# Attention scores from a two-part float32r split, two heads at a time, in place of a three-part bfloat16 split

## What was changed

The three bfloat16 parts become two float32r parts ("hi", "lo"), and three products of parts (hi hi, hi lo, lo hi) stand on 48 partitions. Two heads stand side by side in the stacks, one from partition 0, one from partition 64. Pass A fills two banks with two heads' scores, and one VectorE operation reduces both. The shift no longer goes through TensorE and ScalarE: VectorE transposes it in blocks of 32x32, and eight transfers bring it into the stack. Pass A runs 12 fills further ahead. The values are read where they lie, without a copy by step, and the loops over steps are written out. One row is appended to the context, a copy of the last, so that the key counts are even. In the second pass each of the two matmuls of a pair waits for the exponential that frees its own bank.

```diff
-Q_PARTS = [0, 0, 0, 1, 1, 2]
-K_PARTS = [0, 1, 2, 0, 1, 0]
+FILLS = 2 * QT * KC
+LEAD = 12
+TURN = 3
+Q_PARTS = ["hi", "hi", "lo"]
+K_PARTS = ["hi", "lo", "hi"]
+A_SHARE = [3, 2, 3, 2, 3, 2, 3, 2, 3, 2, 3, 2, 2]
...
+        def keys(s, p, i, k0, n, rows=ROWS):
+            return k_stack[64 * i:64 * i + rows, s // NC % 2, p, k0:k0 + n]
+        def queries(s, p, i, q0, n, rows=ROWS):
+            return q_stack[64 * i:64 * i + rows, s % NC, p, q0:q0 + n]
+        def b_bank(e):
+            return ps_b[:, e % 3, :]
...
+            def stage_shift(s, p):
+                sp.wait_ge(shift_turned, 2 * s + p + 1)
+                for i in range(2):
+                    rows = slice(64 * i + PARTS, 64 * i + ROWS)
+                    dst = q_stack[rows, s % NC, p, :].bitcast(F32).rearrange("r (t b x) -> r t b x", t=QT, b=P // 32)
+                    for b in range(P // 32):
+                        at_ = 32 * b + 2 * QT * i
+                        sp.dma_start(dst[:, :, b, :], shift_t[p][at_:at_ + 2 * QT, :]).then_inc(shift_staged[p], 16)
...
+            def maximum(a):
+                s, p, t, j = fill_at(a)
+                dve.wait_ge(a_filled, a + 1)
+                banks = ps_a[:, 2 * (a % 2):2 * (a % 2) + 2, 0:KPW[j]]
+                nc.vector.reduce_max(piece_max[:, p, :, t, j], banks, axis=AX.X).then_inc(a_reduced, 1)
...
+            def fill_a(a):
+                s, p, t, j = fill_at(a)
...
+                wait(pe, a_reduced, a - 1)
+                for i in range(2):
+                    last = mm(ps_a[:, 2 * (a % 2) + i, 0:KPW[j]], queries(s, p, i, t * P, P, PARTS),
+                              keys(s, p, i, KP0[j], KPW[j], PARTS), start=True, stop=True)
+                last.then_inc(a_filled, 1)
+            def scores(s, k, p):
+                e = EXPS * s + HG * k + 2 * p
+                if k == 0:
+                    pe.wait_ge(shift_staged[p], 8 * 16 * (s + 1))
+                w = min(P, NKP - P * k)
+                for i in range(2):
+                    wait(pe, exp_done, e + i - 2)
+                    mm(b_bank(e + i)[0:w, :], keys(s, p, i, k * P, w), queries(s, p, i, 0, QC),
+                       start=True, stop=True).then_inc(b_filled, 1)
...
+            def step(s):
+                a = FILLS * (s + 1) + LEAD
+                last = s == STEPS - 1
                 for k in range(KT):
+                    n = min(A_SHARE[k], max(NFILLS - a, 0))
+                    scores(s, k, 0)
+                    if n:
+                        fill_a(a)
...
+                    scores(s, k, 1)
+                    for f in range(1, n):
+                        fill_a(a + f)
+                    if k:
+                        probs_times_v(s, k - 1)
+                    elif s:
+                        probs_times_v(s - 1, KT - 1)
```

More of the change, by code:

```diff
@@ L48 @@
 KC = 4
[L49 to L52, removed]
+NKP = NK + 1
+KP0 = [400 * j for j in range(KC)]
+KPW = [400] * (KC - 1) + [NKP - 400 * (KC - 1)]
+PARTS = 3 * D
+ROWS = PARTS + 2
 VW = 32
@@ L59 @@
 ROUTE_W = 2 * (E + 2)
-FILLS = QT * HG * KC + HG
 EXPS = KT * HG
-Q_PARTS = [0, 0, 0, 1, 1, 2]
-K_PARTS = [0, 1, 2, 0, 1, 0]
[L68 to L85, removed]
+FILLS = 2 * QT * KC
+NFILLS = STEPS * FILLS
+LEAD = 12
[3 more added lines that the diff above has]
+A_SHARE = [3, 2, 3, 2, 3, 2, 3, 2, 3, 2, 3, 2, 2]
+assert sum(A_SHARE) == FILLS
 V_EARLY = 8
-ONES_EARLY = 6
-LATER = ([("v", k) for k in range(V_EARLY, KT)]
-         + [(kind, 2 * c + a) for c in range(1, NC) for kind in "xq" for a in range(2)]
+LATER = ([(kind, 2 + a) for kind in "xq" for a in range(2)]
+         + [("v", k) for k in range(V_EARLY, KT)]
+         + [(kind, 2 * c + a) for c in range(2, NC) for kind in "xq" for a in range(2)]
          + [("k", KC + j) for j in range(KC)])
-LN_AT = {10: ("norm", 2), 20: ("stats", 3), 30: ("norm", 3)}
+LN_AT = {2: ("norm", 2), 6: ("stats", 3), 10: ("norm", 3)}
 COST = {"v": 2, "x": 2, "q": 4, "k": 3}
+FIRST_K, LAST_K = ("k", KC - 1), ("k", 2 * KC - 1)
 def projection_order():
@@ L109, in projection_order @@
     out += [("p", what) for what in (("k", 0), ("x", 0), ("x", 1), ("k", 1), ("q", 0), ("q", 1), ("k", 2), ("k", 3))]
-    out += [("split", ("k", KC - 1)), ("mid", ("k", KC - 1)), ("split", ("q", 1)), ("stats", 1), ("stats", 2), ("norm", 1)]
+    out += [("split", FIRST_K), ("split", ("q", 1)), ("stats", 1), ("stats", 2), ("norm", 1)]
     out += [("p", ("v", k)) for k in range(V_EARLY)]
-    later, due, spent = list(LATER), [], 0
-    for f in range(FILLS):
+    later, spent, total = list(LATER), 0, sum(COST[k] for k, _ in LATER)
+    for f in range(FILLS + LEAD):
         if f in LN_AT:
             out.append(LN_AT[f])
-        kind, u, j = A_FILLS[f]
-        if later and (kind == "shift" or len(later) > 1 and spent * FILLS <= f * sum(COST[k] for k, _ in LATER)):
+        while later and spent * FILLS <= f * total:
             what = later.pop(0)
@@ L121, in projection_order @@
             out.append(("p", what))
-            if what[0] == "q" and what[1] % 2:
+            if what[0] == "q" and what[1] % 2 or what == LAST_K:
                 out.append(("split", what))
-                due.append((f + 8, what))
         out.append(("a", f))
[L126 to L130, removed]
+    assert not later
     return out
@@ L262, in flamingo_block @@
         rstd1 = sb("rstd1", [P, 16])
-        piece_max = sb("piece_max", [P, HG * QT, KC])
-        neg_max = sb("neg_max", [P, HG * QT])
-        shift = sb("shift_parts", [P, HG * QT, 2], BF16)
+        piece_max = sb("piece_max", [P, 2, 2, QT, KC])
+        neg_max = sb("neg_max", [P, 2, 2 * QT])
+        shift = [sb(f"shift_parts{p}", [P, 32]) for p in range(2)]
+        shift_t = [sb(f"shift_turned{p}", [P, 32]) for p in range(2)]
         rden = sb("rden", [P, QT, H])
@@ L323, in flamingo_block, with fill_at @@
         d_filled, combined, stored = sem("d_filled"), sem("combined"), [sem(f"stored{t}") for t in range(QT)]
[L326 to L332, removed]
-        def out_at(s):
[L335 to L347, removed]
+        def keys(s, p, i, k0, n, rows=ROWS):
+            return k_stack[64 * i:64 * i + rows, s // NC % 2, p, k0:k0 + n]
+        def queries(s, p, i, q0, n, rows=ROWS):
+            return q_stack[64 * i:64 * i + rows, s % NC, p, q0:q0 + n]
+        def fill_at(a):
+            s, r = a // FILLS, a % FILLS
+            return s, r // (QT * KC), r // KC % QT, r % KC
+        def out_at(s):
+            return big[:, s * QC:(s + 1) * QC]
+        def b_bank(e):
+            return ps_b[:, e % 3, :]
         def consumer(what):
@@ L357, in parts_of @@
             if kind == "q":
[L358 to L367, removed]
+                cols = slice(n // 2 * QC, (n // 2 + 1) * QC)
+                return q_hi[:, :, cols], q_lo[:, :, cols]
+            return k_hi[:, n // KC, :], k_lo[:, n // KC, :]
         block = ctx.enter_context(nc.Block())
@@ L390, in _, with stage_k @@
                 sp.dma_start(x_in[:, QT * c:QT * (c + 1), :], x_chunks[c]).then_inc(x_loaded[c], 16)
-            def stage_k(g, parts=(0, 1, 2)):
-                if parts[0] == 0:
-                    wait(sp, k_staged, 6 * 16 * g)
+            def stage_k(g, parts=("hi", "lo")):
                 for part in parts:
[L399 to L404, removed]
@@ L408, in stage_q @@
+                    for r in range(3):
+                        for i in range(2):
+                            if K_PARTS[r] == part:
+                                dst = k_stack[64 * i + D * r:64 * i + D * (r + 1), g % 2, :, :].bitcast(F32)
+                                sp.dma_start(dst, src[32 * i:32 * i + 32, :]).then_inc(k_staged[g % 2], 16)
+            def stage_q(s, parts=("hi", "lo")):
                 g, c = s // NC, s % NC
-                if parts[0] == 0:
-                    wait(sp, q_staged[s % 2], 6 * 16 * (s // 2))
@@ L419, in stage_v @@
-            def stage_v(s):
-                g = s // NC
-                wait(sp, v_staged[s % 2], 16 * (s // 2))
-                sp.dma_start(v_grp[s % 2][:, :], v_mem[:, g * VG:(g + 1) * VG]).then_inc(v_staged[s % 2], 16)
-            for part in range(3):
+                    if part == "hi":
+                        wait(sp, q_staged[s % 2], 3 * 2 * 16 * (s // 2))
+                        sp.wait_ge(*((q_copied, 2 * c + 2) if c else (q_high, 1)))
+                    else:
+                        sp.wait_ge(q_split[c], 1)
@@ new lines, in stage_q @@
+                    src = (q_hi if part == "hi" else q_lo)[64 * (g % 2):64 * (g % 2) + 64, g // 2, c * QC:(c + 1) * QC]
+                    for r in range(3):
+                        for i in range(2):
+                            if Q_PARTS[r] == part:
+                                dst = q_stack[64 * i + D * r:64 * i + D * (r + 1), c, :, :].bitcast(F32)
+                                sp.dma_start(dst, src[32 * i:32 * i + 32, :]).then_inc(q_staged[s % 2], 16)
+            def stage_shift(s, p):
```

(171 more changed lines are left out.)

186 lines of the change are left out of this document (54 added, 132 removed).

## The program it belongs to

```python
def attention(q, k, v):           # q = layernorm(x); k = v = ctx
    qh, kh, vh = heads(q @ Wq.T + bq), heads(k @ Wk.T + bk), heads(v @ Wv.T + bv)
    attn = softmax(einsum('bhqd,bhkd->bhqk', qh, kh) * D ** -0.5)
    return merge(einsum('bhqk,bhkd->bhqd', attn, vh)) @ Wo.T + bo

x = x + tanh(g_xattn) * attention(layernorm(x), ctx, ctx)
x = x + tanh(g_ffn) * experts(layernorm(x))   # top 2 of 8 experts, and a shared one
```

## The kernel as it stood

| | before |
|---|---|
| time, median of 3 runs | 976.14 us (975.73 to 977.83) |
| span of the profiled execution | 972.3 us |
| TensorE (PE) busy | 921.5 us, 95% |
| TensorE weight loads (PEld) | 445.8 us, 46% |
| VectorE (DVE) busy | 736.3 us, 76% |
| ScalarE (ACT) busy | 591.0 us, 61% |
| GpSimd (POOL) busy | 179.7 us, 18% |
| chain that ended last | TensorE 84%, VectorE 8%, issue 3% |
| 1024 maxima of pass A (VectorE) | 520.1 us |
| 832 exponentials (ScalarE) | 435.7 us |
| 832 score matmuls of the second pass | 312.6 us |
| 1024 score matmuls of pass A | 292.1 us |
| 1664 records of the values' product | 222.5 us |

### One profiled run, no edit

One profiled execution on the slowest core, in us unless ns is written; L12 is line 12 of the kernel. 1 busy time (PEld: TensorE's weight loads), 2 busy tenths in 40 slices (PEclk: granted clock), 3 DMA queues, 4 the chain that ended last, 5 costly groups with the idle time before them and its releaser, 6 DMA issues.

```text
span 972.3 us, 19994 instructions
## 1 busy us (share of the span) xinstructions
PE 921.5 (95%) x5332; PEld 445.8 (46%) x5332; DVE 736.3 (76%) x1561; ACT 591.0 (61%) x1113; POOL 179.7 (18%) x266
## 2 busy tenths in 40 slices
PE   5678999999999999999999999999879999999998
PEld 3433333333333333333333333333336888888887
DVE  5788878878879887797887887988754657666564
ACT  2236777777777777777777777777654242332422
POOL 6635100000000000000000000000652232332232
PEclk9789999999999999999999999999989999999999
DMA  5626010110401101041011032020010020100000
GB/s 192 84 87 84 1 53 1 53 49 3 97 5 51 51 0 51 22 80 51 0 51 47 5 126 120 35 83 16 1 66 0 1 77 12 66 22 0 12 12 22
DMA packets 24643, 43.46 MB, mean 45 GB/s; under 512 B 3744, under 2 KB 17312, under 8 KB 24608
## 3 DMA queue, kind: packets, MB, share of 16 engines
q1 hardware_dynamic: 24608, 43.02, 15.7%
HBM read 11.88 MB, written 2.10 MB: 14 GB/s over the span
## 4 chain that ended last, share of the span: by engine, by line
PE 84%; DVE 8%; issue 3%; ACT 2%; POOL 1%; DMA 1%; DVEq 0%; SPq 0%; POOLq 0%; ACTq 0%
PE ps_b L1097 21%; PE ps_o L1080 20%; PE ps_a L1060 17%; PE ps_a L1197 12%; PE ps_b L1217 6%; PE ps_a L1065 2%; ACT probs L710 1%; DVE xn L873 1%; DVE x_in L786 1%; DVE piece_max L819 1%; PE ps_o L1039 1%; DVE dw_hi L850 1%; DMA q_stack<-q_part 1%; PE ps_b L1039 1%; PE ps_b L1011 1%
## 5 line engine op out<-in xcount | busy, mean ns | idle before, releaser
L819 DVE TENSOR_REDUCE piece_max<-ps_a 128x1 f32<-128x400 f32 (+1 forms) x1024 | 520.1, 567 | 107.2 <-PE ps_a L1060 101.8
L710 ACT ACTIVATE probs<-ps_b 128x512 f32<-128x512 f32 (+1 forms) x832 | 435.7, 602 | 141.5 <-PE ps_b L1097 138.8
L1097 PE MATMUL ps_b<-q_stack,k_stack 98*128 (+2 forms) x832 | 312.6, 385 | 3.8 <-ACT probs L710 1.6
L1060 PE MATMUL ps_a<-k_stack,q_stack 96*128 (+2 forms) x1024 | 292.1, 336 | 14.1 <-DMA q_stack<-q_part 8.5
L1080 PE MATMUL ps_o<-probs,v_group 128*32 128x512 f32 (+1 forms) x1664 | 222.5, 607 | 0.7 <-ACT probs L710 0.7
L1097 PEld LDWEIGHTS ps_b<-q_stack,k_stack 98*128 (+2 forms) x832 | 80.2, 98 | 272.0 <-issue 203.2
L1060 PEld LDWEIGHTS ps_a<-k_stack,q_stack 96*128 (+1 forms) x1024 | 99.7, 98 | 90.6 <-DVE piece_max L819 15.9
L531 POOL CAST shift_parts<-neg_max 128x4 bf16<-128x4 f32 x64 | 12.1, 188 | 562.8 <-DVE neg_max L824 562.5
L602 POOL TENSOR_TENSOR hidden_lo<-hidden,hidden_hi 128x512 fp32r<-128x512 f32 x48 | 61.9, 1289 | 171.1 <-ACT hidden_hi L738 171.1
L747 ACT ACTIVATE silu<-ps_a 128x512 f32<-128x512 f32 x48 | 28.7, 598 | 93.7 <-PE ps_a L1197 93.7
L921 DVE TENSOR_TENSOR hidden<-silu,ps_a 128x512 f32<-128x512 f32 x48 | 33.0, 687 | 61.8 <-ACT silu L747 60.6
(11 more groups left out here) (178 smaller groups left out, 874.0 us busy)
## 6 DMA issues: line engine op xcount, KB each, us to landing
v_group<-v_all SPq DMA_DIRECT2D x16, 832.0 KB, 4.1
q_stack<-q_part SPq DMA_DIRECT2D x96, 64.0 KB, 2.8
k_stack<-k_part SPq DMA_DIRECT2D x24, 200.1 KB, 6.5
outT<-attention_out SPq DMA_DIRECT2D x4, 1024.0 KB, 6.4
x_in<-in_x SPq DMA_DIRECT2D x4, 512.0 KB, 8.9
gu<-in_gu SPq DMA_DIRECT2D x2, 1024.0 KB, 7.7
x_again<-in_x SPq DMA_DIRECT2D x4, 512.0 KB, 3.8
result<-res SPq DMA_DIRECT2D x16, 128.0 KB, 1.7
```

The lines of the kernel that those rows point to most:

```text
L710: nc.scalar.activation(probs[0:KW[k], (k + par) % 2, h, :], ps_b[0:KW[k], b_bank(i, par), :], ACT.Exp, scale=SCALE).then_inc(exp_done, 1)
L819: nc.vector.reduce_max(piece_max[:, u, j:j + 1], ps_a[:, f % 4, 0:KPW[j]], axis=AX.X).then_inc(a_reduced, 1)
L1060: mm(ps_a[:, f % 4, 0:KPW[j]], queries(s, h, t * P, P, 0, SPLIT), keys(s, h, KP0[j], KPW[j], SPLIT), start=True, stop=True).then_inc(a_fil ...
L1097: mm(ps_b[0:KW[k], b_bank(i, par), :], keys(s, h, k * P, KW[k]), queries(s, h, 0, QC), start=True, stop=True).then_inc(b_filled, 1)
```

## On the chip

Change in run time: +12.8%.

| | before | after |
|---|---|---|
| time, median | 975.93 us (974.57 to 977.83) | 1103.26 us (1098.27 to 1116.79) |
| ratio, 95% interval | | 1.1282 (1.1245 to 1.1319) |
| span of the profiled execution | 972.3 us | 1114.6 us |
| mean granted clock of TensorE in it | 0.99 | 0.79 |

The kernel is 13% slower. Ratios are taken over the executions that are nearest to a kernel's fastest and medians over all of them, and the profiled execution of after is the slowest of its four.

What follows compares the result with a forecast made beforehand. TensorE bounds the attention steps before, a loop through three score banks after: 0.06 + 0.23 + 0.35 + 1.00 + 0.45 + 0.60 = 2.7 us a tile, saving 64 us and a few at the start: 908 us, range 872 to 962.

Steps and rivals of the forecast that it cites:

- TensorE bounds the attention steps: Attention steps of the kernel before: TensorE is the limit, busy 198.95 of 200 us, 39.4 us a step, 3.03 us a key tile.
- cut its demand to about 2.0 us a key tile: TensorE's work per key tile, if pairs overlap: 0.46 + 0.5 + 1.0 = 2.0 us.
- Pairs stream together: Matmuls of two heads, three float32r pieces of 16 rows each, fit the array's rows and overlap; no separate saving given.
- Float32r is no slower than bfloat16 in columns: Matmuls in the new number format: one of 512 columns starts 0.23 us after the last, no slower than bfloat16.
- The loop through the banks: Three score banks: head 3's matmul waits for head 0's exponential, fills, product and next pair follow; 2.7 us a tile.
- the 68 us forecast: Saving over the kernel: 0.33 x 195 = 64 us over 13 tiles and some 15 steps, a few more at the start.
- VectorE would have room: Maximum pass: VectorE needs 2.50 us for five maxima before, then 2.3 us a tile at 0.93 us a pair.
- The strongest way to a slower time: Attention tiles: pairs do not overlap and float32r weight loads show, about 3.2 us a tile, near 1010 us; slower 0.17.
- the shift's eight small transfers land in time: Shift of each step: it takes eight small transfers, which land before the step needs them, if narrowly; no size given.
- A gain at the start: Start of the kernel: the shorter split saves a few us more.

## Afterwards

### Why the prediction was wrong

The main cause of the slowdown is TensorE's clock. In the attention steps the changed kernel ran some 428 us at 1.2 GHz, where a step takes 59.0 us; at 2.4 GHz it takes 38.4 us. By an estimate from these figures that costs about 149 us, more than the whole difference of 142 us between the two profiled spans. Issuing one of the four score matmuls of each key tile a second time, in a gap and with no other change, brought the time from 1103.26 to 988.13 us, and 400 us of steps that had stood at a granted clock of 0.71 stood at 1.00.

The Trainium skill's page "TensorE: Matmul & The Clock Gate" describes the kind under "A second HAM failure mode: psum-queue depth-cycling": a kernel that cycles through PSUM banks leaves TensorE idle for short moments between groups of matmuls, and its clock swings between the two levels. The trace agrees: waits of 0.27 to 0.43 us within each full-clock tile, and granted clocks that go from 1.00 to 0.50 and back several times.

Point by point:

- "TensorE bounds the attention steps", and pairs and the faster form cut its demand to about 2.0 us a key tile: right in direction. In a full-clock tile of 2.79 us it has something to stream for 2.36 us (0.43 us less), more than forecast and less than the 3.03 us of before. This is where it went wrong: every term came from rows at full clock (1.00), and a lower clock was put at nothing, without a reason. But before was at 1.00 with TensorE busy 198.95 of 200 us; an engine that the forecast itself gave 2.0 us of work in a loop of 2.7 us is another case. The step that failed is the one from "TensorE has less to do" to "the new loop runs at the old clock": it ran 428 us at half of it, which cost about 149 us. With long waits put into the kernel before, so that TensorE was busy only 77% of the time, its granted clock fell as well, to 0.85 from 200 to 600 us.
- Pairs stream together: right. Two matmuls of 512 columns lie in 0.51 us. The Trainium skill's "TensorEngine Tiling (Array Packing)", under "Key Properties", says that tiles run independently and in parallel, and the trace agrees. Float32r is no slower than bfloat16 in columns: right as well, the fill (a pair of matmuls of the maximum pass) after a pair of scores frees the array in 0.18 us.
- The loop through the banks at 2.7 us a tile: the mechanism was right, the size off; it measured 2.95 us at full clock, worth 0.25 x 208 = 52 us. So with no loss of clock the change would have gained some 6 us by the estimate (a span of 966 us against 972.3), and not the 68 us forecast. The first pair takes 0.34 us to the next matmul, not 0.23: its weight loads start with it (both at 355.43 us in one tile) and not ahead of it, as that of the third head does (load at 355.77, matmul at 355.95). A tile with three fills takes 3.15 us, because a fill more streams and the last one waits for VectorE. That VectorE would have room was wrong too: taking the product of values ahead, into the wait for the exponential, left the full-clock step at 38.4 us and put a wait of 0.67 us for VectorE in its place.
- The strongest way to a slower time was named as pairs that do not overlap, near 1010 us. The time went to that side by another way.
- That the shift's eight small transfers land in time: right, no wait of TensorE for them shows in the trace, and seven tiles of 2.79 us (two fills) and six of 3.15 us make up the 38.4 us of a full-clock step. A gain at the start did not come: the values' product of the first tile starts at 103.9 us, before at 96.2 us; the clock had fallen at about 90 us.

One part of the change can be told apart: that each score matmul waits for its own bank alone. With the two matmuls of a pair waiting together, the kernel took 1032.33 us, 71 us less, at the same 38.5 us a full-clock step. The other 56 us over the kernel before stand beside a clock that is still short of full (0.86 from 200 to 600 us); no run tells the pairs from the waits in them.

What stays open is what brings the clock back. At half clock the changed kernel's TensorE shows no gap (40.00 of 40 us busy) and stays there from about 90 to 288 us; with pairs kept together it shows gaps and comes back within 30 us. Pairs that start together are not needed for that. With the product of values moved into the wait, the matmuls of a pair start 0.24 us apart in the tile that was read, TensorE is busy no more of a full-clock step (33.79 of 38.44 us, in the changed kernel 34.84 of 38.42), and yet the granted clock from 200 to 600 us was 0.92 in place of 0.71, and the time 1019.69 us. That single matmuls on half of the array's rows hold the clock down does not fit either, for the matmul issued twice was such a one, and with it the clock held. From the first finished step to 800 us the clock of the changed kernel fell three times, each 1.3 to 1.5 us after ScalarE began to copy a finished step's output; no run fills that place alone.

### What to carry to other kernels

When TensorE is the bound at 95% and a change takes a good part of its work away, price the new loop at both clock levels, and look for who fills the gaps. If the faster form leaves waits in every tile, a repeated matmul in the wait is a cheap test of whether the clock is what costs. Then try other orders of the same work: letting the matmuls of a pair wait together took 71 us off, and moving the product into the wait took 84 us off, with no matmul more and at the same 38.4 to 38.5 us a full-clock step.

### What the runs showed of the hardware that was not expected

- More work, less time: 208 matmuls more took 115 us off, and 1024 more took 69 us off.
- An engine that is busy 40.00 of 40 us can be at half speed: the records of a slower clock are longer and close the gaps, so the busy share rises as the work done falls. The granted clock has to be read beside it.
- One VectorE maximum over two banks (800 elements, 0.99 us each in a row) took as long as two over one bank each (five of 400 elements in 2.50 us, 0.50 us each): joining them saved nothing.
